# Windowed attention: the queries' inverse norm moved from the rotated queries to the scale of the exponentials, and the copy of the value sums placed between two exponentials

## The chip, the cores and the metric

The kernel runs on one core of one Trainium2 chip. The metric is the device time of one execution in microseconds (us). A core has a matrix engine (TensorE, in profiles PE, with its weight loads as PEld), VectorE (DVE), ScalarE (ACT), GpSimd (POOL) and SyncE (SP), which issues the transfers. The engines run their own instruction streams and meet at semaphores.

## The reference

A decoder block on 32 sequences of 128 tokens of width 128: a small causal self-attention, a cross-attention, and then six layers of windowed attention with an MLP each. Nearly all of the time goes into the six layers, and the change touches only their attention. There, with 16 heads of 64 columns and windows of 32 tokens:

```python
q = l2norm(q) * qs            # l2norm(t) = t / max(|t|, 1e-12), per token and head
k = l2norm(k) * ksc
q = q * cos * scale + rotate_half(q) * sin * scale
k = k * cos * inv + rotate_half(k) * sin * inv
sim = einsum('bhwie,bhwje->bhwij', bq, bk2) * QK_SCALE      # each window sees itself and the one before
sim = where(mask, -finfo.max, sim)
attn = softmax(sim, -1)
out = einsum('bhwij,bhwje->bhwie', attn, bv2)
x = out @ Wo + x
```

Dividing a query by its norm and rotating it commute, since the norm is one number per token and head. So the division may be done before the scores, or to a whole row of scores.

## The kernel before

The layers' attention works in groups of four heads of one sequence: 4 groups for each of 32 sequences, 128 groups a layer, 768 in all. One step of the pipeline (`win_step`, with the step's number j modulo 8) handles several groups at different stages: the projection of group g in step g, the turn of its heads four steps later (`WIN.turn`), its scores and maxima and exponentials five steps later, the division by the row sums six, the sums of values seven, the output product eight steps later. Every engine walks through the same steps by a program of its own order; nothing but semaphores holds them together. Eight steps make the body of a loop on VectorE, ScalarE and GpSimd; the first eleven and the last eight steps of a layer are written out, and TensorE's program is written out as a whole.

One step does this, engine by engine, in program order:

- TensorE (`win_whole_array`, `win_tiles`): the projection of queries and keys (line 737, six products with the values'), the turn of probabilities (797), the turn of the rotated heads (730), the output product (848, waits for `c_sum`), in every fourth step, the one with j % 4 = 3, the turn of a new sequence (714, 715), then the scores (769 and 776, which release `c_scores`) and the value sums (828). The value sums wait for `c_scaled`, the divided probabilities.
- VectorE (`win_step`): by_cos (1561) and by_sin (1569), the two products of the rotation, from the projection; `win_recip` (1601) and `win_scale` (1611), which make prob of the group six steps back; `win_max` (1593), which writes the negated row maxima `top` of the group five steps back; `win_norms` (1576) and `win_clamp` (1586), the squared norms of the step's own group. With j % 4 = 1 it copies a sequence (tok, 1537); with j % 4 = 3 it makes xt_low (1543) and adds to y (1618).
- ScalarE (`win_step`): a copy of values and turned probabilities (1127), the squares (1107, wait for by_sin), a copy of the turned heads (1098), in every fourth step xt_high (1087), the copy of the value sums (1136, releases `c_sum`), and four exponentials, one a head (1116, with `top` as bias and an accumulator for the row sum, which is read out by an instruction of its own; the last releases `c_exp`).
- GpSimd (`win_step`): the addition of by_cos and by_sin (1280); in odd steps the inverse norms of two groups by a power (1288, rnorm); in even steps the scaling of two groups' rotated queries and keys by them (1300, in place, 128x512 each), which releases `c_unit` for TensorE's turn of heads.

SyncE issues the transfers that move value rows between partitions, behind ScalarE's copy of values.

Of the kernel before, what the change touches and what calls it, by code (L numbers as in the profile page):

```python
# [17 lines left out]
ALU = mybir.AluOpType  # L18
# [3 lines left out]
P = 128  # L22
# [128 lines left out]
def build(nc, x_in, ctx_in, a_w, a_m, b_wq, b_bq, b_wk, b_bk, b_wv, b_bv, b_wo, b_bo, wqkv, q_scale, k_scale,  # L151
          wo, ln_g, ln_b, w1, b1, w2, b2, const_d, out):
    with ExitStack() as stack:
# [57 lines left out]
        norm2g = ring("norm2g", 2, [P, 2, 2 * HG])  # L211
        rnorm = ring("rnorm", 2, [P, 2, 2 * HG])
        by_cos = ring("by_cos", 2, [P, 2, HG, DH])
# [157 lines left out]
        c_nrm2g = sem("c_norm2_guarded")  # L371
        c_rn = sem("c_rnorm")
        c_rot = sem("c_rotated")
        c_unit = sem("c_unit")
# [632 lines left out]
        def _(act):  # L1007
# [100 lines left out]

            def win_exponentials(layer, it, j):
                if here(it, j, WIN.exp):  # L1110
                    m = layer * GROUPS + it * STEPS + j - WIN.exp
                    jl = (j - WIN.exp) % STEPS
                    act.wait_ge(c_top, m + 1)
                    for h in range(HG):
                        at = win_ps[jl % 2][:, h // 2, h % 2 * KEYS:(h % 2 + 1) * KEYS]
                        last = nc.scalar.activation(at, at, ACT.Exp, bias=top[jl % 2][:, h:h + 1], accum_out=psum_raw[jl % 2][:, h:h + 1])  # L1116
                    last.then_inc(c_exp, 1)

# [27 lines left out]
            def win_step(layer, it, j):  # L1146
                win_copy_values(layer, it, j)
                win_square(layer, it, j)
                win_copy_heads(layer, it, j)
                win_copy_next(layer, it, j)  # L1150
                win_copy_sums(layer, it, j)
                win_exponentials(layer, it, j)

# [83 lines left out]
        def _(pool):  # L1237
# [44 lines left out]
            def win_rnorm(layer, it, j):  # L1282
                if j % 2 == 1 and here(it, j, 1):
                    g = layer * GROUPS + it * STEPS + j - 1
                    u = layer * UNITS + it * (STEPS // 2) + j // 2
                    pool.wait_ge(c_nrm2g, g + 2)
                    slot = j // 2 % 2
                    nc.gpsimd.tensor_tensor(rnorm[slot][:, :, :].rearrange("t g n -> t (g n)"), norm2g[slot][:, :, :].rearrange("t g n -> t (g n)"),  # L1288
                                            neg_half[:, :], ALU.pow).then_inc(c_rn, 1)

            def win_unit(layer, it, j):
                if j % 2 == 0 and here(it, j, 2):
                    g = layer * GROUPS + it * STEPS + j - 2
                    u = layer * UNITS + it * (STEPS // 2) + j // 2 - 1
                    slot = (j // 2 - 1) % 2
                    pool.wait_ge(c_rn, u + 1)
                    pool.wait_ge(c_rot, g + 2)
                    for i in range(2):
                        at = rotated[(j - 2) % 4 + i][:, :, :, :].rearrange("t a h d -> t (a h) d")
                        nc.gpsimd.tensor_tensor(at, at, rnorm[slot][:, i, :].unsqueeze(2).to_broadcast([P, 2 * HG, DH]), ALU.mult).then_inc(c_unit, 1)  # L1300

# [101 lines left out]
        def _(dve):  # L1403
# [184 lines left out]
            def win_max(layer, it, j):  # L1588
                if here(it, j, WIN.top):
                    m = layer * GROUPS + it * STEPS + j - WIN.top  # L1590
                    slot = (j - WIN.top) % 2
                    dve.wait_ge(c_scores, 2 * m + 2)
                    nc.vector.tensor_reduce(top[slot][:, :].rearrange("q (e i) -> q e i", e=2), win_ps[slot].rearrange("q e (i k) -> q e i k", i=2),  # L1593
                                            AX_X, ALU.max, negate=True).then_inc(c_top, 1)

# [24 lines left out]
            def win_step(layer, it, j):  # L1620
# [3 lines left out]
                win_scale(layer, it, j)  # L1624
                win_max(layer, it, j)
                win_norms(layer, it, j)
                win_clamp(layer, it, j)
# [61 lines left out]
            def drain(layer):  # L1689
                for j in range(WIN_DRAIN):  # L1690
                    win_recip(layer, ENDED, j)
                    win_scale(layer, ENDED, j)
                    win_max(layer, ENDED, j)
                    win_add(layer, ENDED, j)
                    if j == 0:
# [159 lines left out]
```

## Time and profile before

| | us |
|---|---|
| median of 3 runs | 4082.11 (4078.78 to 4083.34) |
| the profiled execution | 4079.09 |
| its span, from the first to the last instruction | 4077.2 |
| busy in it: TensorE / VectorE / ScalarE / GpSimd | 3769.5 / 3329.4 / 3208.0 / 3370.7 |

Six layers follow one another; their attention takes some 452 us each from the sixth step to the last, and the short stretches between hold the drain of the pipeline, the MLP and the filling for the next layer. The granted clock of TensorE is 1.00 in the steady stretches. A busy share is an average: what a piece of work is worth is read from who waits for whom where it stands.

### The profile page before, as it was taken

Reading aid. Unit: us, or ns where it says so; the run is one execution under the profiler, and the core shown is the slowest. Engines: PE = TensorE matmul, PEld = TensorE weight load, DVE = VectorE, ACT = ScalarE, POOL = GpSimd, SP = SyncE. Lnnn points to the kernel's source line nnn. Section 1 sums busy time; section 2 is a strip of 40 time slices with the busy share of each in tenths; the row PEclk is TensorE's granted clock in tenths of the full one; section 3 lists DMA queues with packets and bytes.
Section 4 is the critical chain, followed back from the end, with each engine's and each line's share of the span. In section 5 each row is a group of like instructions: output and inputs, shape, how many; then the busy total and the mean of one; then the engine's idle time right before and its main releaser. Section 6 shows DMA issues by size and latency. Waiting matters only on the chain.

```text
span 4077.2 us, 163553 instructions
## 1 busy us (share of the span) xinstructions
PE 3769.5 (92%) x61792; PEld 3141.1 (77%) x61792; DVE 3329.4 (82%) x8896; ACT 3208.0 (79%) x11601; POOL 3370.7 (83%) x2461
## 2 busy tenths in 40 slices
PE   7998885999989999989999899999899998999997
PEld 5665664888877888868888778888688887788886
DVE  7998887888878888878888788888788887888885
ACT  6888995888866888848888668888488886688883
POOL 4554445999978999959999779999599997799992
PEclk9999997999999999999999999999999999999999
DMA  3000000111112111112111121111121111111111
GB/s 87 0 0 1 0 0 21 39 39 38 37 37 55 38 38 37 41 36 54 38 37 38 35 56 39 36 39 39 37 54 37 37 39 35 41 38 37 39 39 42
DMA packets 302004, 145.50 MB, mean 36 GB/s; under 512 B 83989, under 2 KB 293779, under 8 KB 301459
## 3 DMA queue, kind: packets, MB, share of 16 engines
q1 hardware_dynamic: 301458, 137.25, 13.9%
q8 instruction: 461, 7.55, 0.8%
q14 instruction: 85, 0.69, 0.1%
HBM read 21.85 MB, written 2.10 MB: 6 GB/s over the span
## 4 chain that ended last, share of the span: by engine, by line
PE 62%; DVE 22%; issue 8%; ACT 4%; POOL 3%; DVEq 1%; SPq 0%; DMA 0%; ACTq 0%; POOLq 0%
PE bank L737 18%; PE bank L848 7%; PE pair L828 7%; PE pair L776 7%; PE bank L730 6%; PE pair L769 5%; PE pair L911 4%; PE bank L797 3%; DVE top L1517 3%; DVE by_sin L1569 3%; DVE norm L1576 2%; DVE qk_parts L1492 2%; DVE top L1593 2%; PE bank L714 2%; DVE prob L1611 2%
## 5 line engine op out<-in xcount | busy, mean ns | idle before, releaser
L1288 POOL TENSOR_TENSOR rnorm<-norm2g,neg_half 128x16 f32<-128x16 f32 x384 | 1118.7, 2913 | 28.0 <-DVE norm2g L1586 22.7
L1280 POOL TENSOR_TENSOR rotated<-by_cos,by_sin 128x512 f32<-128x512 f32 x768 | 994.8, 1295 | 41.9 <-DVE by_sin L1569 41.6
L1116 ACT ACTIVATE pair<-pair,top 128x64 f32<-128x64 f32 x3072 | 895.0, 293 | 82.8 <-DVE top L1593 82.8
L1300 POOL TENSOR_TENSOR rotated<-rotated,rnorm 128x512 f32<-128x512 f32 x768 | 788.4, 1051 | 0.5
L737 PE MATMUL bank<-wqkv_high,xt_high 128*128 128x512 f32 (+1 forms) x1536 | 661.7, 431 | 13.2 <-ACT squares L1107 12.1
L1107 ACT ACTIVATE squares<-bank 128x512 f32<-128x512 f32 x768 | 458.7, 597 | 258.5 <-DVE by_sin L1569 217.3
L1116 ACT ACTIVATION_READ_ACCUMULATOR pair<-pair,top 128x1 f32 x3072 | 654.6, 213 | 0.0
L776 PE MATMUL pair<-qk_t 64*32 64x64 f32 (+1 forms) x18432 | 608.7, 217 | 0.0
L1561 DVE TENSOR_TENSOR by_cos<-bank,rot_cos 128x512 f32<-128x512 f32 x768 | 528.3, 688 | 82.7 <-PE bank L737 45.0
L1593 DVE TENSOR_REDUCE top<-pair 128x4 f32<-128x256 f32 x768 | 325.1, 423 | 279.3 <-PE pair L776 274.1
L1576 DVE TENSOR_REDUCE norm<-squares 128x8 f32<-128x512 f32 x768 | 519.2, 676 | 10.8 <-ACT squares L1107 10.1
L737 PE MATMUL bank<-wqkv_low,xt_high 128*128 128x512 f32 (+1 forms) x1536 | 522.5, 340 | 0.0
L1569 DVE TENSOR_TENSOR by_sin<-bank,sin_now 128x512 f32<-128x512 f32 x768 | 522.0, 680 | 0.0
L737 PE MATMUL bank<-wqkv_high,xt_low 128*128 128x512 f32 (+1 forms) x1536 | 521.5, 340 | 0.0
L1270 POOL TENSOR_TENSOR kz_parts<-qk_parts,cst 128x512 fp32r<-128x512 f32 x256 | 266.6, 1041 | 307.2 <-DVE qk_parts L1492 307.2
L1127 ACT ACTIVATE vout_all<-bank 128x512 f32<-128x512 f32 (+1 forms) x810 | 478.2, 590 | 53.6 <-PE bank L737 52.5
L828 PE MATMUL pair<-vout_all 64*64 64x64 f32 x6096 | 432.6, 229 | 87.0 <-issue 42.9
L848 PE MATMUL bank<-wo_sb,prob_t 128*128 128x128 f32 x3072 | 477.8, 279 | 27.0 <-ACT prob_t L1136 22.0
L730 PE MATMUL bank<-cst,rotated 128*128 128x128 f32 x3072 | 463.3, 273 | 0.0
L776 PEld LDWEIGHTS pair<-qk_t 64*32 64x32 f32 (+1 forms) x18432 | 458.0, 116 | 0.0
L1098 ACT ACTIVATE qk_t<-bank 128x512 f32<-128x512 f32 x768 | 455.0, 592 | 1.6 <-PE bank L730 1.6
L848 PEld LDWEIGHTS bank<-wo_sb,prob_t 128*128 128x128 f32 x3072 | 407.9, 193 | 38.3 <-ACT prob_t L1136 23.6
(151 smaller groups left out, 8980.1 us busy)
## 6 DMA issues: line engine op xcount, KB each, us to landing
vmoved<-vout_all SPq DMA_DIRECT2D x1152, 64.0 KB, 2.1
ctx_all<-vout_all SPq DMA_DIRECT2D x384, 64.0 KB, 2.1
wqkv_sb<-in_L_ffn_Wqkv_dram SPq DMA_DIRECT2D x36, 256.0 KB, 3.8
ctx_all<-y SPq DMA_DIRECT2D x48, 128.0 KB
ctx_all<-y SPq DMA_DIRECT2D x48, 127.0 KB
wo_sb<-in_L_ffn_Wo_dram SPq DMA_DIRECT2D x6, 512.0 KB, 10.1
out_dram<-y SPq DMA_DIRECT2D x8, 256.0 KB, 3.5
w_sb<-in_L_ffn_W_dram SPq DMA_DIRECT2D x6, 341.0 KB, 3.3
```

Of the source, the lines that this page charges most:

```text
L730: last = nc.tensor.transpose(heads_ps[:, k * P:(k + 1) * P], flat[:, k * P:(k + 1) * P], ident)
L737: last = nc.tensor.matmul(dst, a[slot][:, :], w[:, which, cols], start=(n == 0), stop=(n == 2))
L776: last = nc.tensor.matmul(win_ps[jl % 2][lower:lower + n, e, i * KEYS:(i + 1) * KEYS], qk_t[jl % 4][rows, q0:q0 + n], qk_t[jl % 4][rows, k ...
L828: last = nc.tensor.matmul(out_ps[e * DH:(e + 1) * DH, lower:lower + width], values_of(j, i, e, n), vout[j][rows, e * P + lower:e * P + low ...
L848: last = nc.tensor.matmul(acc_ps[:, 0:P], prob_t[(j - 1) % 2][:, i, :], wo_sb[:, k * P:(k + 1) * P], start=(k == 0), stop=(k == 2 * NG - 1))
L1116: last = nc.scalar.activation(at, at, ACT.Exp, bias=top[jl % 2][:, h:h + 1], accum_out=psum_raw[jl % 2][:, h:h + 1])
L1280: nc.gpsimd.tensor_tensor(rotated[j % 4][:, :, :, :], by_cos[j % 2][:, :, :, :], by_sin[j % 2][:, :, :, :], ALU.add).then_inc(c_rot, 1)
L1288: nc.gpsimd.tensor_tensor(rnorm[slot][:, :, :].rearrange("t g n -> t (g n)"), norm2g[slot][:, :, :].rearrange("t g n -> t (g n)"), neg_hal ...
L1300: nc.gpsimd.tensor_tensor(at, at, rnorm[slot][:, i, :].unsqueeze(2).to_broadcast([P, 2 * HG, DH]), ALU.mult).then_inc(c_unit, 1)
L1561: nc.vector.tensor_tensor(by_cos[j % 2][:, :, :, :], got, table(rot_cos, layer).unsqueeze(2).to_broadcast([P, 2, HG, DH]), ALU.mult).then_ ...
L1569: nc.vector.tensor_tensor(rows(by_sin[j % 2]), got, rows(sin_now), ALU.mult).then_inc(c_sin, 1)
L1576: nc.vector.tensor_reduce(pair[:, :, 0:1], squares[:, :, :], AX_X, ALU.add).then_inc(c_nrm2, 1)
```

## The change

Four edits belong together.

1. `win_unit` on GpSimd scales only the keys, 128x256 a group in place of 128x512. The rotated queries stay without their inverse norm.
2. The scores of a query are then too large by its norm. `win_max` writes the negated maximum into a new tile, `peak`, and a new instruction on VectorE, `win_top`, multiplies the four numbers of a row with the queries' inverse norms into `top`, which is the exponentials' bias as before. `win_top` waits for `peak` (`c_peak`).
3. The exponentials take the queries' inverse norm as their scale, an operand per partition like the bias. `rnorm` has four buffers in place of two, since it is now read longer.
4. In ScalarE's `win_step` the copy of the value sums stands between the second and the third exponential; before it stood ahead of all four. In the first five steps (`win_copies`) and the drain the order is as before.

```diff
-        rnorm = ring("rnorm", 2, [P, 2, 2 * HG])
+        rnorm = ring("rnorm", 4, [P, 2, 2 * HG])
+        peak = ring("peak", 2, [P, HG])
...
-            def win_exponentials(layer, it, j):
+            def win_exponentials(layer, it, j, heads=range(HG)):
...
-                    for h in range(HG):
+                    for h in heads:
                         at = win_ps[jl % 2][:, h // 2, h % 2 * KEYS:(h % 2 + 1) * KEYS]
-                        last = nc.scalar.activation(at, at, ACT.Exp, bias=top[jl % 2][:, h:h + 1], accum_out=psum_raw[jl % 2][:, h:h + 1])
-                    last.then_inc(c_exp, 1)
+                        q = 2 * (h % 2) + h // 2
+                        last = nc.scalar.activation(at, at, ACT.Exp, bias=top[jl % 2][:, h:h + 1], scale=rnorm[jl // 2][:, jl % 2, q:q + 1],
+                                                    accum_out=psum_raw[jl % 2][:, h:h + 1])
+                    if h == HG - 1:
+                        last.then_inc(c_exp, 1)
...
+                win_exponentials(layer, it, j, range(0, 2))
                 win_copy_sums(layer, it, j)
-                win_exponentials(layer, it, j)
+                win_exponentials(layer, it, j, range(2, HG))
...
-                        at = rotated[(j - 2) % 4 + i][:, :, :, :].rearrange("t a h d -> t (a h) d")
-                        nc.gpsimd.tensor_tensor(at, at, rnorm[slot][:, i, :].unsqueeze(2).to_broadcast([P, 2 * HG, DH]), ALU.mult).then_inc(c_unit, 1)
+                        at = rotated[(j - 2) % 4 + i][:, 1, :, :]
+                        nc.gpsimd.tensor_tensor(at, at, rnorm[slot][:, i, HG:2 * HG].unsqueeze(2).to_broadcast([P, HG, DH]), ALU.mult).then_inc(c_unit, 1)
...
-                    nc.vector.tensor_reduce(top[slot][:, :].rearrange("q (e i) -> q e i", e=2), win_ps[slot].rearrange("q e (i k) -> q e i k", i=2),
-                                            AX_X, ALU.max, negate=True).then_inc(c_top, 1)
+                    nc.vector.tensor_reduce(peak[slot][:, :].rearrange("q (e i) -> q e i", e=2), win_ps[slot].rearrange("q e (i k) -> q e i k", i=2),
+                                            AX_X, ALU.max, negate=True).then_inc(c_peak, 1)
+
+            def win_top(layer, it, j):
+                if here(it, j, WIN.top):
+                    m = layer * GROUPS + it * STEPS + j - WIN.top
+                    jl = (j - WIN.top) % STEPS
+                    dve.wait_ge(c_peak, m + 1)
+                    nc.vector.tensor_tensor(top[jl % 2][:, :].rearrange("q (e i) -> q e i", e=2), peak[jl % 2][:, :].rearrange("q (e i) -> q e i", e=2),
+                                            rnorm[jl // 2][:, jl % 2, 0:HG].rearrange("q (i e) -> q e i", e=2), ALU.mult).then_inc(c_top, 1)
...
                 win_max(layer, it, j)
+                win_top(layer, it, j)
                 win_norms(layer, it, j)
```

VectorE, step 5 of the loop's body, before (the words in brackets are the semaphores that an instruction waits for):

```order
L1561 TENSOR_TENSOR by_cos<-bank,rot_cos 128x512 [waits c_proj]
L1569 TENSOR_TENSOR by_sin<-bank,sin_now 128x512
L1601 RECIPROCAL rsum<-psum_raw 128x4 [waits c_exp]
L1611 TENSOR_TENSOR prob<-pair,rsum 128x256 [waits c_pturn,c_rsum]
L1592 ISA
L1593 TENSOR_REDUCE top<-pair 128x4 [waits c_scores]
L1576 TENSOR_REDUCE norm<-squares 128x8 [waits c_squares_done]
L1586 TENSOR_REDUCE norm2g<-norm 128x8 [waits c_norm2]
```

and the same step after the change:

```order
L1567 TENSOR_TENSOR by_cos<-bank,rot_cos 128x512 [waits c_proj]
L1575 TENSOR_TENSOR by_sin<-bank,sin_now 128x512
L1615 RECIPROCAL rsum<-psum_raw 128x4 [waits c_exp]
L1625 TENSOR_TENSOR prob<-pair,rsum 128x256 [waits c_pturn,c_rsum]
L1598 ISA
L1599 TENSOR_REDUCE peak<-pair 128x4 [waits c_scores]
L1607 TENSOR_TENSOR top<-peak,rnorm 128x4 [waits c_peak]
L1582 TENSOR_REDUCE norm<-squares 128x8 [waits c_squares_done]
L1592 TENSOR_REDUCE norm2g<-norm 128x8 [waits c_norm2]
```

One instruction is new, the product between the maxima and the norm, and it waits for the instruction just ahead of it.

ScalarE, step 1 of the loop's body, before:

```order
L1127 ACTIVATE vout_all<-bank 128x512 [waits c_v_proj]
L1107 ACTIVATE squares<-bank 128x512 [waits c_norm2,c_sin_done]
L1097 REGISTER_ALU
L1098 ACTIVATE qk_t<-bank 128x512 [waits c_heads]
L1136 ACTIVATE prob_t<-pair 128x256 [waits c_value]
L1116 ACTIVATE pair,psum_raw<-pair,top 128x64 [waits c_top]
L1116 ACTIVATE pair,psum_raw<-pair,top 128x64 x3
```

and after:

```order
L1132 ACTIVATE vout_all<-bank 128x512 [waits c_v_proj]
L1109 ACTIVATE squares<-bank 128x512 [waits c_norm2,c_sin_done]
L1099 REGISTER_ALU
L1100 ACTIVATE qk_t<-bank 128x512 [waits c_heads]
L1119 ACTIVATE pair,psum_raw<-pair,top,rnorm 128x64 [waits c_top]
L1119 ACTIVATE pair,psum_raw<-pair,top,rnorm 128x64
L1141 ACTIVATE prob_t<-pair 128x256 [waits c_value]
L1119 ACTIVATE pair,psum_raw<-pair,top,rnorm 128x64 [waits c_top]
L1119 ACTIVATE pair,psum_raw<-pair,top,rnorm 128x64
```

The copy of the value sums (prob_t) went behind two exponentials, and each exponential has rnorm as a further operand.

## Rows read from the trace of the kernel before

**Rows 1.** Busy time by stretch, steady part of layer 2: PE, PEld, DVE, ACT, POOL.
```profile
1273.00:1725.00 452.00, 443.05 (x8592) 379.50 (x8591) 379.36 (x940) 387.48 (x1489) 448.05 (x304) 1.00 0.17 41
```

**Rows 2.** Line 1300, GpSimd's scaling: durations (ns, min/median/max), and who waited for it (us, times).
```profile
L1300 POOL TENSOR_TENSOR rotated<-rotated,rnorm x768: 1032/1047/1110, 705.7 to 3979.2; 128x512 f32<-128x512 f32 x192
...
  PEld bank L730: 0.2, 1
```

**Rows 3.** GpSimd in order of time (start us, us, engine, line), two steps.
```profile
1415.77 2.91 POOL L1288 TENSOR_TENSOR rnorm<-norm2g,neg_half 128x16 f32<-128x16 f32 x1
...
1421.89 1.30 POOL L1280 TENSOR_TENSOR rotated<-by_cos,by_sin 128x512 f32<-128x512 f32 x1
1423.14 2.91 POOL L1288 TENSOR_TENSOR rnorm<-norm2g,neg_half 128x16 f32<-128x16 f32 x1
```

**Rows 4.** The chain that ended last, in order of time (start us, us, what).
```profile
1414.47 0.42 DVE top L1593
...
1417.97 0.55 PE pair L828 x24
```

**Rows 5.** VectorE in order of time; in brackets idle time before, and its releaser.
```profile
1414.47 0.42 DVE L1593 TENSOR_REDUCE top<-pair 128x4 f32<-128x256 f32 x1 [0.81 <-PE pair L776]
1414.81 0.67 DVE L1576 TENSOR_REDUCE norm<-squares 128x8 f32<-128x512 f32 x1
1415.52 0.17 DVE L1586 TENSOR_REDUCE norm2g<-norm 128x8 f32<-128x16 f32 x1
1415.62 0.29 DVE L1543 TENSOR_TENSOR xt_low<-bank,xt_high 128x128 fp32r<-128x128 f32 x1
...
1417.29 0.17 DVE L1601 RECIPROCAL rsum<-psum_raw 128x4 f32<-128x4 f32 x1
1417.49 0.42 DVE L1611 TENSOR_TENSOR prob<-pair,rsum 128x256 f32<-128x256 f32 x1
...
1421.72 0.42 DVE L1593 TENSOR_REDUCE top<-pair 128x4 f32<-128x256 f32 x1 [0.44 <-PE pair L776]
...
1424.40 0.17 DVE L1601 RECIPROCAL rsum<-psum_raw 128x4 f32<-128x4 f32 x1
1424.60 0.42 DVE L1611 TENSOR_TENSOR prob<-pair,rsum 128x256 f32<-128x256 f32 x1
...
1429.20 0.42 DVE L1593 TENSOR_REDUCE top<-pair 128x4 f32<-128x256 f32 x1 [0.81 <-PE pair L776]
```

**Rows 6.** TensorE's weight loads in order of time.
```profile
1416.38 0.53 PEld L848 LDWEIGHTS bank<-wo_sb,prob_t 128*128 128x128 f32 x4
...
1417.96 0.13 PEld L828 LDWEIGHTS pair<-vout_all 64*64 64x64 f32 x1 [0.21 <-DVE prob L1611]
...
1424.69 0.31 PEld L776 LDWEIGHTS pair<-qk_t 64*64 64x64 f32 x8
1425.08 0.13 PEld L828 LDWEIGHTS pair<-vout_all 64*64 64x64 f32 x1
```

**Rows 7.** Line 1280, GpSimd's addition: who waited for it (us, times).
```profile
  DVE by_cos L1561: 5.7, 18
```

**Rows 8.** ScalarE: the last exponential's read-out in a step, and two groups by line.
```profile
1423.43 0.22 ACT L1116 ACTIVATION_READ_ACCUMULATOR pair<-pair,top 128x1 f32 x1
...
L1173 ACT ACTIVATE ctx_all<-pair,mlp_now 128x512 f32<-128x512 f32 x96 | 65.4, 688 | 9.0 <-PE pair L911 6.9
L1161 ACT ACTIVATE rotated<-bank,mlp_now 128x512 f32<-128x512 f32 x48 | 37.5, 781 | 110.9 <-PE bank L887 110.2
```

**Rows 9.** VectorE and GpSimd in order of time, at the start of layer 3.
```profile
1823.07 2.91 POOL L1288 TENSOR_TENSOR rnorm<-norm2g,neg_half 128x16 f32<-128x16 f32 x1 [1.56 <-DVE norm2g L1586]
...
1823.76 0.68 DVE L1644 TENSOR_TENSOR y<-y,b_sb 128x512 f32<-128x512 f32 x1
...
1829.56 0.68 DVE L1644 TENSOR_TENSOR y<-y,b_sb 128x512 f32<-128x512 f32 x1
...
1829.72 1.65 POOL L1280 TENSOR_TENSOR rotated<-by_cos,by_sin 128x512 f32<-128x512 f32 x1
```

More of the change, by code:

```diff
@@ L372, in build @@
         c_rn = sem("c_rnorm")
+        c_peak = sem("c_peak")
         c_rot = sem("c_rotated")
@@ L1286, in win_rnorm @@
                     pool.wait_ge(c_nrm2g, g + 2)
-                    slot = j // 2 % 2
-                    nc.gpsimd.tensor_tensor(rnorm[slot][:, :, :].rearrange("t g n -> t (g n)"), norm2g[slot][:, :, :].rearrange("t g n -> t (g n)"),
+                    slot = j // 2
+                    nc.gpsimd.tensor_tensor(rnorm[slot][:, :, :].rearrange("t g n -> t (g n)"), norm2g[slot % 2][:, :, :].rearrange("t g n -> t (g n)"),
                                             neg_half[:, :], ALU.pow).then_inc(c_rn, 1)
@@ L1294, in win_unit @@
                     u = layer * UNITS + it * (STEPS // 2) + j // 2 - 1
-                    slot = (j // 2 - 1) % 2
+                    slot = (j // 2 - 1) % 4
                     pool.wait_ge(c_rn, u + 1)
@@ L1693, in drain @@
                     win_max(layer, ENDED, j)
+                    win_top(layer, ENDED, j)
                     win_add(layer, ENDED, j)
```

## The prediction

> **What bounds the kernel now.** I read the stretches first. In the steady part of a layer GpSimd is busy 448 of 452 us, TensorE 443, VectorE only 379 and ScalarE 387 [rows 1]. That looks like a kernel held by GpSimd, with TensorE close behind. Who is waited for says something else. TensorE's loads for the head turns (line 730) waited for GpSimd's scaling (line 1300) once, 0.2 us, in the whole execution [rows 2]. GpSimd's four instructions of two steps come round in 7.37 us, from 1415.77 to 1423.14 [rows 3], that is 3.69 us a step. It is full because it is only a little faster than the rest, and nobody stands still for it.
>
> The chain of waits names who is slow: it goes from the maxima (top) through a run of VectorE's work to TensorE's value sums on line 828 [rows 4]. VectorE's own rows show how [rows 5]. Call the steps 0 to 3 by j modulo 4. The top of step 3 starts at 1414.47, after 0.81 us of waiting for scores. Behind it VectorE does norm, norm2g, xt_low, the addition to y, by_cos and by_sin without a break, and prob of step 0 starts at 1417.49 and ends at 1417.91. TensorE loads for step 0's value sums at 1417.96, 0.05 us behind, having stood idle for it [rows 6]. From there TensorE is late instead: the top of step 1 waits 0.44 us for scores and starts at 1421.72; the prob of step 2 ends at 1424.60 + 0.42 = 1425.02; TensorE's loads follow at 1425.08, again 0.05 us behind; and the next top of step 3 starts at 1429.20 [rows 5, 6]. So four steps are one ring of 14.73 us with four legs and no slack in any:
>
> - VectorE, top of step 3 to the sums of step 0: 1417.97 - 1414.47 = 3.50
> - TensorE, those sums to the scores of step 1: 1421.72 - 1417.97 = 3.75
> - VectorE, top of step 1 to the sums of step 2: 1425.08 - 1421.72 = 3.36
> - TensorE, those sums to the scores of step 3: 1429.20 - 1425.08 = 4.12
>
> VectorE is busy 84% of the time and still on the path, since its gaps (before top) lie just where TensorE holds the ring.
>
> **The added multiplication on VectorE.** It stands between top and norm, so in every step, and in both VectorE legs of the ring. No row shows a 4-element product. Its own length: 0.17 us, that of the small instructions norm2g and rsum [rows 5]. It needs the maxima just written, and waits for their semaphore: prob, which waits in that way for rsum, starts 0.03 us after rsum's end (1417.29 + 0.17 to 1417.49). Norm needs nothing of it, and follows as xt_low follows norm2g, 0.10 us after its start (1415.52 to 1415.62). Now norm starts 0.34 us after top (1414.47 to 1414.81). Then it starts 0.42 + 0.03 + 0.10 = 0.55 us after: **0.21 us more** a step. Lower bound: if the wait cost nothing and the product began while the maxima drain, as norm does now, 0.34 + 0.10 - 0.34 = 0.10. Upper bound: if norm followed as late as prob follows rsum's start (0.20), 0.42 + 0.03 + 0.20 - 0.34 = 0.31. I take 0.21, since each of its three pieces has a row of the same kind. Nothing hides it in the two VectorE legs; in the other two steps VectorE's gap and TensorE's wait take it.
>
> Queued behind the waiting product on VectorE are norm, norm2g, the by_cos and by_sin of the next step and prob; TensorE waits for prob, ScalarE for by_sin, GpSimd for norm2g. The exponentials see their bias 0.03 + 0.17 = 0.20 us later.
>
> Sum: 768 groups are 192 rounds of four steps, with two VectorE legs each: 192 x 2 x 0.21 = **+81 us**; by the bounds, +38 to +119. The straight ends of a layer and its drain are counted like the loop.
>
> **GpSimd's scaling is halved.** 256 columns instead of 512. Line 1300 takes 1.047 us for 512 [rows 2], so half of them save at most 0.52 us a group, and over two steps 7.37 us falls to no less than 6.3. Since the ring is 14.73 us per four steps, two rounds of GpSimd (14.74) already just keep pace, and nobody waits, this gives nothing in the steady part. At the start of a layer by_cos does wait for GpSimd's addition, 5.7 us in 18 times altogether [rows 7]; so -6 to 0, and I take half, -3.
>
> **ScalarE's exponentials get a second operand per partition, and the value sums go between the second and the third.** With a bias operand alone 128x512 takes 0.688 us (line 1173), with bias and scale 0.781 (line 1161) [rows 8]: 0.09 us for each exponential, 0.36 a step, if it costs as there. What covers it: the exponentials of step 1 end at 1423.43 + 0.22 = 1423.65, and VectorE's reciprocal that needs them comes at 1424.40 [rows 5, 8]. After the change they start with the top's end plus 0.20, 1421.72 + 0.42 + 0.20 = 1422.34, about where they start now, and take 0.36 us more, plus some 0.28 for the copy that now stands among them: they end near 1424.3, still ahead of a reciprocal that itself moves to 1424.61. Without that cover the excess would enter the same leg. The copy of the sums, moved past two exponentials, ends in step 3 at about 1415.1 + 2 x 0.38 + 0.38 = 1416.25, and TensorE loads its product for line 848 at 1416.38 [rows 6]; were it later, it would first eat the wait for prob that follows. Its queue holds no DMA, so nothing else moves. I take 0; if the cover missed 0.1 us in both legs, it would be 192 x 2 x 0.1 = +38.
>
> **Sum.** The profiled execution took 4079.1 us (span 4077.2), 3 us under the median of 4082.1. 4079 + 81 - 3 = 4157, and 3 us on top for the median: **4160 us**, 2% slower. By the bounds 4114 (38 - 6) to 4201.
>
> **Rivals.**
> - *GpSimd is the bound after all, and the change is faster.* For it: 99% busy [rows 1]. Against it: 0.2 us waited for it [rows 2]. If it set the pace, and the product found VectorE's gaps, the steps would fall to what TensorE needs without its waits for prob: 0.21 us in step 0, and in step 2 the 0.08 us from the end of its score loads (1424.69 + 0.31) to 1425.08 [rows 6]; 192 x 0.29 = 56 us less, 4026. It decides from the point where the ring's VectorE legs have more than 0.21 us of slack; the rows show 0.05. Chance 0.08.
> - *The product meets GpSimd at a shared path to memory.* Both of its operands lie in SBUF, unlike those of the other VectorE instructions of the loop, which read at most one from there. The rows show such a meeting: y<-y,b_sb, with two SBUF operands, starts at 1829.56, and GpSimd's addition, begun at 1829.72, takes 1.65 us [rows 9] in place of the 1.30 of line 1280 elsewhere [rows 3]. The addition to b_sb at 1823.76, inside GpSimd's power (1823.07, 2.91 us), took its 0.68 us like every other. So what counts is whether the product falls into GpSimd's additions and scalings, not into its power. In steps 0 and 2 it would come at about 1418.4, inside the power of 1415.77 + 2.91 [rows 3]: free. In step 1 it comes at 1422.2, and GpSimd's addition stands at 1421.89 to 1423.19 now; with the two scalings shorter by up to 1.05 together it would end near 1422.2, so the product meets its end or just misses it. If it were caught half way, 0.5 us in both legs, 192 x 2 x 0.5 = 192 us more: 4352. Chance 0.13. The Trainium skill, on the page SBUF — State Buffer, section Who interferes with whom, says that a VectorE instruction with two SBUF inputs contends with a GpSimd instruction that reads SBUF, and that whichever comes first blocks the other for its whole length; the row of 1.65 us agrees, and the undisturbed one inside the power doesn't. By that rule taken whole, power included, steps 0 and 2 would be held too.
> - *ScalarE's longer exponentials show.* +38 us, 4198: it decides from the point where they end later than the reciprocal comes, 0.3 us away by the sum above. Chance 0.05.
> - *The product hides.* VectorE is idle 0.81 and 0.44 us before top; if the ring had more slack than the rows say: 4079 to 4085. Chance 0.10.
> - The forecast itself: 0.64.
>
> **How the numbers follow.** The range goes from the forecast's lower bound, 4114, to 4260, some half of the way into the meeting with GpSimd; what it leaves out is faster, unchanged, and the other half of that meeting. A change under 0.2%, 8 us, can't be told from none. Faster 0.08; same 0.09 (the product hides, mostly); slower 0.83.
>
> **What would show it.** Right: norm starts 0.55 us after the maxima; TensorE's idle time before line 828 for prob grows by 0.2 us in steps 0 and 2; four steps take 15.15 us; GpSimd stands idle some 1 us in two steps, before rnorm; the reciprocals still wait for nothing. Wrong: products of well over 0.2 us (a meeting with GpSimd), reciprocals that wait for the exponentials (ScalarE), or a ring that stays at 14.73 (slack that I didn't see).

## The result, and the profile after

The changed kernel takes **4230.5 us** (median of 4 runs, 4227.8 to 4233.0) against 4082.6 before (4078.8 to 4083.3): ratio 1.0364, 95% interval 1.0346 to 1.0382, so 3.6% slower. The forecast was 4160; the range, up to 4260, holds the result, but 70 us of it have no term in the sum.

The page of the profile after: its span, and each engine's busy time.

```profile
span 4230.6 us, 164321 instructions
...
PE 3842.4 (91%) x61792; PEld 3168.4 (75%) x61792; DVE 3528.1 (83%) x9664; ACT 3418.2 (81%) x11601; POOL 3049.2 (72%) x2461
...
PE 50%; DVE 31%; issue 9%; ACT 6%; DMA 2%; DVEq 1%; SPq 1%; POOL 1%; ACTq 0%; POOLq 0%
```

The last line is the chain of waits by engine. The steady stretch that [rows 1] showed before looks like this now (columns: busy time and instructions of PE, PEld, DVE, ACT, POOL; granted clock; DMA):

```profile
1300.00:1700.00 400.00, 379.13 (x7181) 319.77 (x7178) 347.46 (x891) 351.10 (x1240) 333.12 (x255) 1.00 0.16 40
```

GpSimd, full before, is busy 333 of 400 us, 83%, and TensorE has fallen from 98% to 95%. The page's groups by line say who is waited for (busy us, mean ns of one; then the engine's idle time ahead of it, and what ended most of it):

```profile
L1119 ACT ACTIVATE pair<-pair,top,rnorm 128x64 f32<-128x64 f32 x3072 | 1161.5, 378 | 365.6 <-DVE top L1607 357.4
L1294 POOL TENSOR_TENSOR rnorm<-norm2g,neg_half 128x16 f32<-128x16 f32 x384 | 1115.7, 2905 | 385.0 <-DVE norm2g L1592 385.0
...
L850 PE MATMUL bank<-wo_sb,prob_t 128*128 128x128 f32 x3072 | 493.1, 284 | 64.9 <-ACT prob_t L1141 61.0
```

ScalarE stands 357 us before its exponentials for the new product (line 1607), where before the change it stood 83 us for the maxima:

```profile
L1116 ACT ACTIVATE pair<-pair,top 128x64 f32<-128x64 f32 x3072 | 895.0, 293 | 82.8 <-DVE top L1593 82.8
```

TensorE's product of line 850 waits 61 us for ScalarE's copy of the sums (22 before). Not all of this is loss: run 3 below, which has no product, has 202 and 33 us there and nearly the time of before. The product by itself (smallest, median, largest of the 768, in ns):

```profile
L1607 DVE TENSOR_TENSOR top<-peak,rnorm x768: 161/164/1478, 717.3 to 4149.8; 128x4 f32<-128x4 f32 x192
```

Half of them take what the prediction gave them, 0.16 us; one takes nine times as much. Added up, the products last 101 us longer than 768 x 0.161. VectorE in order of time, in the fourth layer, shows where. 2632.90 begins a new turn of the loop over eight steps; the peak of 2634.74 is that of its step 0, that of 2639.19 of step 1, that of 2643.09 of step 2:

```profile
2632.90 0.69 DVE L1567 TENSOR_TENSOR by_cos<-bank,rot_cos 128x512 f32<-128x512 f32 x1 [0.30 <-issue]
2633.51 0.68 DVE L1575 TENSOR_TENSOR by_sin<-bank,sin_now 128x512 f32<-128x512 f32 x1
2634.10 0.17 DVE L1615 RECIPROCAL rsum<-psum_raw 128x4 f32<-128x4 f32 x1
2634.39 0.42 DVE L1625 TENSOR_TENSOR prob<-pair,rsum 128x256 f32<-128x256 f32 x1
2634.74 0.41 DVE L1599 TENSOR_REDUCE peak<-pair 128x4 f32<-128x256 f32 x1
2635.18 1.21 DVE L1607 TENSOR_TENSOR top<-peak,rnorm 128x4 f32<-128x4 f32 x1
2636.31 0.67 DVE L1582 TENSOR_REDUCE norm<-squares 128x8 f32<-128x512 f32 x1
...
2639.19 0.42 DVE L1599 TENSOR_REDUCE peak<-pair 128x4 f32<-128x256 f32 x1
2639.65 0.41 DVE L1607 TENSOR_TENSOR top<-peak,rnorm 128x4 f32<-128x4 f32 x1
...
2643.09 0.42 DVE L1599 TENSOR_REDUCE peak<-pair 128x4 f32<-128x256 f32 x1 [0.15 <-PE pair L778]
2643.55 0.16 DVE L1607 TENSOR_TENSOR top<-peak,rnorm 128x4 f32<-128x4 f32 x1
2643.63 0.68 DVE L1582 TENSOR_REDUCE norm<-squares 128x8 f32<-128x512 f32 x1
```

GpSimd in the same stretch:

```profile
2632.22 2.90 POOL L1294 TENSOR_TENSOR rnorm<-norm2g,neg_half 128x16 f32<-128x16 f32 x1 [1.14 <-DVE norm2g L1592]
2635.09 1.29 POOL L1286 TENSOR_TENSOR rotated<-by_cos,by_sin 128x512 f32<-128x512 f32 x1
2636.33 1.18 POOL L1306 TENSOR_TENSOR rotated<-rotated,rnorm 128x256 f32<-128x256 f32 x2
2638.76 1.27 POOL L1286 TENSOR_TENSOR rotated<-by_cos,by_sin 128x512 f32<-128x512 f32 x1 [1.25 <-DVE by_sin L1575]
```

In step 0 the product starts at 2635.18, 0.09 us after GpSimd's addition (2635.09 to 2636.38), and ends with it, at 2636.39. In step 1 it starts 0.89 us into the addition of 2638.76 and ends at 2640.06, 0.03 behind it. In step 2 it is alone: 0.16 us, and the norm follows the maxima by 2643.63 - 2643.09 = 0.54 us. Counted over the six loops, 60 of 78 products of step 0 take some 1.2 us, those of step 1 0.40 in the median, and those of steps 2 to 7 0.16 to 0.19.

Of the other 18 of step 0, five are the first in the loop of each other layer, with no jump ahead of them, and 13 are those of the third layer. There VectorE comes 0.1 us earlier behind the loop's jump, and the two instructions stand the other way round. VectorE and GpSimd in order of time:

```profile
2055.29 0.41 DVE L1599 TENSOR_REDUCE peak<-pair 128x4 f32<-128x256 f32 x1
2055.74 0.16 DVE L1607 TENSOR_TENSOR top<-peak,rnorm 128x4 f32<-128x4 f32 x1
...
2055.75 1.31 POOL L1286 TENSOR_TENSOR rotated<-by_cos,by_sin 128x512 f32<-128x512 f32 x1
```

The product begins 0.01 us ahead of the addition, takes 0.16 us, and the addition loses 0.02. So the same program has both cases in one run, a tenth of a microsecond apart: eight steps take 30.6 us in that layer and 31.5 in the three after it (medians of the distance between maxima, eight apart).

### The profile page after: what moved, and what is told of

It reads as the page before. It is cut to its first block, busy times and chain, and to the rows that moved or that the text cites. A ratio compares the mean times of both kernels' runs of the same rounds, so it can differ in the third digit from the quotient of the medians.

```text
span 4230.6 us, 164321 instructions
## 1 busy us (share of the span) xinstructions
PE 3842.4 (91%) x61792; PEld 3168.4 (75%) x61792; DVE 3528.1 (83%) x9664; ACT 3418.2 (81%) x11601; POOL 3049.2 (72%) x2461
## 4 chain that ended last, share of the span: by engine, by line
PE 50%; DVE 31%; issue 9%; ACT 6%; DMA 2%; DVEq 1%; SPq 1%; POOL 1%; ACTq 0%; POOLq 0%
PE bank L739 14%; PE bank L850 6%; PE pair L830 6%; PE pair L778 5%; PE bank L732 4%; DVE norm L1582 4%; PE pair L771 4%; PE pair L913 4%; DVE by_cos L1567 3%; DVE peak L1599 3%; DVE top L1523 3%; DVE prob L1625 3%; DVE by_sin L1575 3%; PE bank L799 2%; ACT pair L1119 2%
## 5 line engine op out<-in xcount | busy, mean ns | idle before, releaser
L1119 ACT ACTIVATE pair<-pair,top,rnorm 128x64 f32<-128x64 f32 x3072 | 1161.5, 378 | 365.6 <-DVE top L1607 357.4
L1119 ACT ACTIVATION_READ_ACCUMULATOR pair<-pair,top,rnorm 128x1 f32 x3072 | 626.0, 204 | 0.0
L850 PE MATMUL bank<-wo_sb,prob_t 128*128 128x128 f32 x3072 | 493.1, 284 | 64.9 <-ACT prob_t L1141 61.0
L1599 DVE TENSOR_REDUCE peak<-pair 128x4 f32<-128x256 f32 x768 | 324.3, 422 | 235.6 <-PE pair L778 230.9
L830 PEld LDWEIGHTS pair<-vout_all 64*64 64x64 f32 x6096 | 336.1, 135 | 189.2 <-DVE prob L1625 122.7
L1100 ACT ACTIVATE qk_t<-bank 128x512 f32<-128x512 f32 x768 | 467.2, 608 | 0.0
## 6 DMA issues: line engine op xcount, KB each, us to landing
wo_sb<-in_L_ffn_Wo_dram SPq DMA_DIRECT2D x6, 512.0 KB, 10.1
```

Of the source, the lines that this page charges most:

```text
L830: last = nc.tensor.matmul(out_ps[e * DH:(e + 1) * DH, lower:lower + width], values_of(j, i, e, n), vout[j][rows, e * P + lower:e * P + low ...
L850: last = nc.tensor.matmul(acc_ps[:, 0:P], prob_t[(j - 1) % 2][:, i, :], wo_sb[:, k * P:(k + 1) * P], start=(k == 0), stop=(k == 2 * NG - 1))
```

## The experiments

**Theory A**: the product costs its own 0.2 us a step on the path, and besides it is held by GpSimd's additions where it begins behind one, since both have two operands in SBUF. **Rival B**: ScalarE's longer exponentials are on the path, and the held products lie beside them. **Rival C**: the product of step 0 is long for another reason, such as the jump. Ratios are against the kernel before, run beside each group of runs (medians 4080.5 to 4082.3), so that a difference between runs of two groups is uncertain by some 2 us.

**1. The maxima in PSUM.** They are written there instead of to SBUF, so that the product reads one operand from SBUF; no instruction, wait or order is different.

```
+        peak_ps = [t[:, 2 * P:2 * P + HG] for t in (pair45, pair12)]
-   tensor_reduce(peak[slot] ...   /   tensor_tensor(top ..., peak[jl % 2] ...
+   tensor_reduce(peak_ps[slot] ...   /   tensor_tensor(top ..., peak_ps[jl % 2] ...
```

> The changed kernel, but the maxima (peak) are written to PSUM, so that the product on line 1607 reads one operand from SBUF instead of two; no instruction, wait or order is different. Theory A (the product meets GpSimd): the product of step 0 of the loop (median 1.20 us) and of step 1 (0.40 us) is held by GpSimd's addition since both its operands lie in SBUF; with one of them in PSUM every product takes 0.16 to 0.25 us, and only its own 0.2 us a step stays: 4145 to 4170 us. Rival B (the longer exponentials on ScalarE, 378 ns against 293, are on the path, and the held products lie beside them): at most 20 us are won, 4210 to 4230. Rival C (the product is late for another reason than its operands, such as the loop's jump back): its times stay 1.2 us in step 0, and the time stays at 4230.

**4161.2 us**, ratio 1.0195 (1.0178 to 1.0212). All 768 products are clean (smallest, median, largest in ns):

```profile
L1608 DVE TENSOR_TENSOR top<-pair,rnorm x768: 161/163/164, 717.7 to 4084.3; 128x4 f32<-128x4 f32 x192
```

VectorE and GpSimd in order of time, at the same place of the loop:

```profile
2635.21 0.42 DVE L1600 TENSOR_REDUCE pair<-pair 128x4 f32<-128x256 f32 x1
...
2635.56 1.29 POOL L1287 TENSOR_TENSOR rotated<-by_cos,by_sin 128x512 f32<-128x512 f32 x1
...
2635.67 0.16 DVE L1608 TENSOR_TENSOR top<-pair,rnorm 128x4 f32<-128x4 f32 x1
2635.75 0.68 DVE L1583 TENSOR_REDUCE norm<-squares 128x8 f32<-128x512 f32 x1
```

The product starts 0.11 us after GpSimd's addition, as in the changed kernel, and takes 0.16. B and C fall: the place of the maxima alone is worth 69 us.

**2. The kernel before with the product alone**, the maxima times a tile of ones.

```
-   tensor_reduce(top[slot] ..., negate=True).then_inc(c_top, 1)
+   tensor_reduce(peak[slot] ..., negate=True).then_inc(c_peak, 1)
+   dve.wait_ge(c_peak, m + 1)
+   tensor_tensor(top[slot], peak[slot], ones4, ALU.mult).then_inc(c_top, 1)
```

> The kernel before with only the product added: the maxima go to a buffer of their own, a product with a tile of ones (both operands in SBUF, 128x4) makes the bias from them; exponentials, scaling and copies are as before. Theory A: the product is held by what GpSimd does, and here GpSimd has its full scaling and no gaps, so that an addition or a scaling runs at most products outside the power: in step 1 it would come at 1422.2 with an addition at 1421.89 to 1423.19, about 1 us held in each of two legs at worst, 4230 to 4450. Rival B (ScalarE's exponentials): only the product's 0.2 us, 4140 to 4170, since the exponentials are the old ones. If the other parts of the change (halved scaling, exponentials) matter to where the product falls, the share of held products differs from that of the changed kernel.

**4406.7 us**, ratio 1.0802 (1.0784 to 1.0820): the added product alone is dearer than the whole change. The median product takes 450 ns here:

```profile
L1605 DVE TENSOR_TENSOR top<-peak,ones x768: 161/450/1760, 716.0 to 4326.3; 128x4 f32<-128x4 f32 x192
```

Step 3 shows why (GpSimd and VectorE in order of time):

```profile
2748.78 2.05 POOL L1304 TENSOR_TENSOR rotated<-rotated,rnorm 128x512 f32<-128x512 f32 x2
2750.78 1.29 POOL L1284 TENSOR_TENSOR rotated<-by_cos,by_sin 128x512 f32<-128x512 f32 x1
...
2751.30 0.78 DVE L1605 TENSOR_TENSOR top<-peak,ones 128x4 f32<-128x4 f32 x1
```

Behind two scalings at their full length, 2.05 us, GpSimd's addition is still running when the product comes, and the product ends with it, at 2752.08. With halved scalings (1.18 us) the addition would have begun 0.87 us earlier and been over. So the halved scaling, worth nothing to the path by itself (run 3), seems to spare the changed kernel most of the meetings that its product brings with it: 438 of the 768 products take over 0.2 us here and 169 in the changed kernel, 4407 us against 4230. This is read from the order in the trace; no run undoes the scaling alone beside the product.

**3. The changed kernel without the product.** The exponentials take a bias of 1e-24 from a constant tile, and no maximum is subtracted; the maxima are still taken.

```
-   ACT.Exp, bias=top[jl % 2][:, h:h + 1], scale=rnorm...
+   ACT.Exp, bias=tiny[:, 0, 0:1], scale=rnorm...
-   win_top(layer, it, j)
```

> The changed kernel without the product: the maxima are still taken (on VectorE, with the semaphore that the exponentials wait for), but the exponentials take a bias of 1e-24 from a constant tile instead; their scale stays the norm. No maximum is subtracted. Theory A: all that is lost comes from the product (its own time and the meeting), so that this runs as the kernel before, 4076 to 4090. Rival B: the longer exponentials and the copy among them cost by themselves, 4110 or more. The halved scaling alone would give a little less than before, if GpSimd held anything: below 4070.

**4085.5 us**, ratio 1.0013 (1.0004 to 1.0023). Scale operand, halved scaling and the copy's new place together cost some 4 us; in the loop, the distances between maxima are those of before within 0.02 us for every step. What there is stands at the ends of the layers: the reciprocals, which waited for exponentials 6 times (3.3 us) before, wait 18 times (10.1 us) here.

**4. Without the maxima too.** The exponentials wait for the scores.

```
-   act.wait_ge(c_top, m + 1)
+   act.wait_ge(c_scores, 2 * m + 2)
-   win_max(layer, it, j)
```

> The same without the maxima altogether: the exponentials wait for the scores. No maximum is subtracted (the scores are of normed vectors, so the exponentials stay small). If top stands in both VectorE legs of the ring, with 0.34 us to the norm behind it, 192 x 2 x 0.34 = 131 us less than the run without the product, bounded by TensorE, busy 443 of 452 us: 3960 to 4040. If something else takes the place (ScalarE, whose exponentials then start with the scores, or TensorE at once): 4040 to 4085.

**3973.2 us**, ratio 0.9739 (0.9723 to 0.9755), 2.6% faster than before. The softmax is the same whatever constant is subtracted, and the scores are products of normed vectors, so that the exponentials stay small without it. Of the 131 us that the ring's legs gave, run 4 has 112 against run 3; TensorE is the bound now:

```profile
1300.00:1700.00 400.00, 398.88 (x7942) 345.38 (x7940) 314.45 (x748) 387.93 (x1374) 367.72 (x280) 1.00 0.16 40
```

PE is busy 398.9 of 400 us.

**5 and 6. The maxima in PSUM in step 0 alone, and in all steps but 0.**

```
+   (peak_ps[slot] if j == 0 else peak[slot])      # 5
+   (peak_ps[slot] if j != 0 else peak[slot])      # 6
```

> The changed kernel with the maxima in PSUM in step 0 of the loop alone (one step in eight); the other seven products read both operands from SBUF. In the changed kernel step 0's product takes 1.20 us and step 1's 0.40; with all maxima in PSUM the time was 4161. Theory A: the meeting begins in step 0, where VectorE comes late behind the loop's jump back, and step 1's hold only follows from it; so step 1's products fall to 0.16 us too, and the time is 4160 to 4175. Rival D: step 1 meets the addition by itself; its products stay at 0.4 us, and 0.24 us in some 80 to 96 steps remain: 4180 to 4200.

> The reverse: maxima in PSUM in steps 1 to 7, both operands in SBUF in step 0 alone. Theory A: step 0's product still takes 1.2 us, and most of the 69 us between the changed kernel and the one with all maxima in PSUM stays: 4205 to 4230 (the hold of step 1, 0.24 us in 78 to 96 steps, is all that can be won, 23 us). If the meeting of the other steps mattered as much: 4180 or less.

**4182.7 us** (ratio 1.0251, 1.0234 to 1.0268) and **4195.8 us** (1.0283, 1.0266 to 1.0301). In run 5 the loop is clean but for one product of 0.28 us: step 1's products, still with two operands in SBUF, take 0.16 us as well, and begin 0.01 us after the addition's end, as here in the fourth layer:

```profile
2553.98 1.27 POOL L1287 TENSOR_TENSOR rotated<-by_cos,by_sin 128x512 f32<-128x512 f32 x1 [0.28 <-DVE by_sin L1576]
...
2555.26 0.16 DVE L1608 TENSOR_TENSOR top<-peak,rnorm 128x4 f32<-128x4 f32 x1
```

So their 0.4 us in the changed kernel followed from step 0, as theory A has it. Yet the time lies above A's 4160 to 4175 and in rival D's interval, for a reason that neither had: eight products a layer are still held outside the loop's steady part, in the first nine and the last ten groups. The last one of the fourth layer, with GpSimd's row ahead of it in the order of time:

```profile
2937.84 1.62 POOL L1324 TENSOR_TENSOR w_low<-w_sb,w_high 128x682 fp32r<-128x682 f32 x1
...
2938.02 1.47 DVE L1608 TENSOR_TENSOR top<-peak,rnorm 128x4 f32<-128x4 f32 x1
```

It sits behind the splitting of the next weights. All products of run 5 together last 22 us longer than their shortest, and the time is 4182.7 - 4161.2 = 21.5 us above run 1. Run 6 comes out below A's interval: step 0 alone costs 34.6 us over run 1, from products held for 63 us in all, so that about half of the hold is absorbed. What step 1 is held, 14.4 us in the changed kernel, shows almost whole: 4230.5 - 4195.8 - 21.5 = 13.2. That fits the prediction's ring, where step 1 lies in a leg of VectorE and step 0 in one of TensorE; no run tests it by itself.

**7. The kernel before without the maxima.** It answers run 4. (What was written ahead of it calls the sums' copy behind the exponentials; in the kernel before it stands ahead of them.)

```
-   act.wait_ge(c_top, m + 1)
+   act.wait_ge(c_scores, 2 * m + 2)
-   ACT.Exp, bias=top[jl % 2][:, h:h + 1]
+   ACT.Exp, bias=tiny[:, 0, 0:1]
-   win_max(layer, it, j)
```

> The kernel before (queries scaled by GpSimd, exponentials with a bias alone, the sums' copy behind them) without the maxima: the exponentials wait for the scores and take a bias of 1e-24. It answers the run of the changed kernel without maxima (3973), so the two differ by the change without its product. Theory A (the ring, with GpSimd just behind it): without the maxima the ring is shorter than GpSimd's 7.37 us in two steps, and GpSimd becomes the bound: 29.48 us in eight steps in place of 29.94, 96 times, some 42 us less than before: 4030 to 4060. Rival E (the halved scaling is worth nothing at all, as in the run without the product): 3965 to 3985, like the other.

**4038.5 us**, ratio 0.9900 (0.9883 to 0.9916), 43 us under before, as the 42 by GpSimd's period had it. The steady stretch:

```profile
1300.00:1700.00 400.00, 396.28 (x7744) 338.56 (x7745) 309.46 (x738) 347.74 (x1341) 400.00 (x273) 1.00 0.16 38
```

What TensorE's head turns (line 730) waited for (us, times):

```profile
  POOL rotated L1300: 89.4, 268
```

GpSimd is busy 400.00 of 400 us and is waited for 268 times, where [rows 2] had one wait of 0.2 us.

**8. An instruction in the product's place that needs nothing**: 128x4 from a constant tile, no wait, no semaphore; the exponentials' bias is a constant, as in run 3.

```
-   dve.wait_ge(c_peak, m + 1)
-   tensor_tensor(top ..., peak ..., rnorm ..., ALU.mult).then_inc(c_top, 1)
+   tensor_reduce(top[(j - WIN.top) % 2], tiny[:, 0:HG, :], AX_X, ALU.max)
```

> The changed kernel without the product, and in its place a VectorE instruction of the same size that needs nothing and that nobody needs: 128x4 from 128x8 of a constant tile, with no wait and no semaphore; the maxima themselves release the exponentials, whose bias is 1e-24. It parts the 76 us between the kernel without a product (4085.5) and the one with the product's maxima in PSUM (4161.2) into the instruction and the wait for the maxima. By the prediction's pieces the instruction alone delays the norm by 0.10 us, 192 x 2 x 0.10 = 38: 4115 to 4130. If the wait is what costs: 4085 to 4095; if any instruction in this place costs the whole: 4155 to 4165.

**4103.7 us**, ratio 1.0059 (1.0042 to 1.0076): 18 us over run 3, less than the 38 expected.

```profile
1415.54 0.42 DVE L1599 TENSOR_REDUCE peak<-pair 128x4 f32<-128x256 f32 x1
1415.88 0.15 DVE L1604 TENSOR_REDUCE top<-tiny 128x4 f32<-128x8 f32 x1
1415.94 0.68 DVE L1582 TENSOR_REDUCE norm<-squares 128x8 f32<-128x512 f32 x1
```

The norm starts 0.40 us after the maxima in place of 0.34, so the instruction costs 0.06, not 0.10. In run 1 it starts 0.54 after (2635.21 to 2635.75). Of the product's own 75.7 us (run 1 less run 3) 18 are the instruction, and some 57 go with the wait for the maxima to end. The norm starts 0.14 us later in run 1 than here, and 192 x 2 x 0.14 = 54, so most of the 57 stands in that start; run 8 releases the exponentials earlier too, and no run parts the two.

**9. GpSimd's addition of step 0 waits for the product.**

```
+   if j == 0 and has(it * STEPS + j - WIN.top):
+       pool.wait_ge(c_top, g - WIN.top + 1)
    nc.gpsimd.tensor_tensor(rotated[j % 4], by_cos[j % 2], by_sin[j % 2], ALU.add)
```

> The changed kernel, both operands in SBUF throughout; GpSimd's addition in step 0 of the loop, and there alone, waits until that step's product is done (one more wait in eight steps; no instruction moves on VectorE). In the changed kernel this addition starts 0.10 us ahead of the product and holds it for 1.2 us; in the third layer it starts 0.013 us behind it, and the product takes 0.16 us. Theory A (whichever of the two begins first holds the other): step 0's products take 0.16 us, step 1's too, GpSimd loses some 0.3 us where it has 0.3 to 0.5 us of idle time, and the time is that of the run with the maxima in PSUM in step 0 alone, 4182.7: 4175 to 4195. Rival F (two instructions that overlap are both slowed, whoever begins, or the later addition delays TensorE's head turns): 4200 to 4235.

**4181.1 us**, ratio 1.0242 (1.0225 to 1.0259), the time of run 5 by another way. VectorE's product, then GpSimd:

```profile
2613.22 0.16 DVE L1609 TENSOR_TENSOR top<-peak,rnorm 128x4 f32<-128x4 f32 x1
...
2613.46 1.29 POOL L1288 TENSOR_TENSOR rotated<-by_cos,by_sin 128x512 f32<-128x512 f32 x1 [0.30 <-DVE top L1609]
```

A wait of 0.30 us on GpSimd takes away a hold of 1.0 us (1.20 less 0.16) on VectorE. Rival F falls.

**10 and 11. Two parts of the change undone in run 4**: the scaling at its full width, with the queries normed twice; and the sums' copy ahead of the exponentials.

```
-   at = rotated[...][:, 1, :, :]                       # 10
+   at = rotated[...]  (queries and keys)
-   exponentials 0, 1; copy_sums; exponentials 2, 3     # 11
+   copy_sums; exponentials 0 to 3
```

> The changed kernel without the maxima (3973 us), with GpSimd's scaling back at its full 512 columns; the exponentials keep the norm as their scale, so that the queries are normed twice and the output is another. The kernel before without maxima took 4038, with GpSimd busy all of the time. Theory A (of the change's parts only the halved scaling is worth something there, since GpSimd is the bound): 4030 to 4045. Rival G (the 65 us between those two come from the exponentials' scale or the place of the sums' copy): 3970 to 4000.

> The changed kernel without the maxima, with the copy of the value sums back ahead of the four exponentials, as in the kernel before. The exponentials then start behind that copy (some 0.3 to 0.4 us). Theory A (the place of the copy is worth nothing): 3968 to 3980. Rival H (the exponentials, released by the scores at once, now lie on the path, so that the copy ahead of them costs it up to 0.3 us in each of two legs): up to 192 x 2 x 0.3 = 115 us more, 4000 to 4088.

**4036.6 us** (ratio 0.9892, 0.9876 to 0.9909) and **3977.0 us** (0.9745, 0.9729 to 0.9761). The full width alone gives back run 7's time, with GpSimd again busy all of the time:

```profile
1300.00:1700.00 400.00, 396.21 (x7751) 338.76 (x7748) 309.79 (x737) 381.30 (x1338) 400.00 (x272) 1.00 0.16 38
```

So the halved scaling is worth 63 us as soon as the maxima leave the path, and the place of the copy about nothing: 3977.0 against 3973.2, with intervals that overlap.

## Why the prediction was right in part, and where it failed

The 149 us between the kernel before (4081.4 beside runs 1 to 4) and the changed one come apart so, from the runs' medians:

| | us | from |
|---|---|---|
| the product's own time | 75.7 | run 1 less run 3 |
| products held in the loop | 47.8 | changed kernel less run 5 |
| products held at the layers' ends | 21.5 | run 5 less run 1 |
| the rest of the change | 4.1 | run 3 less before |

- **The ring and its legs: right.** The norm moved by 0.54 - 0.34 = 0.20 us where the prediction had 0.21, and 192 x 2 x 0.20 = 77 where the runs have 75.7. There was no slack in either VectorE leg. In the half of the loop that the prediction read, from step 3 to step 7, four steps take 15.12 us in the changed kernel (median of the distances between maxima; 14.70 before), where 15.15 was foretold. The one piece off is how closely the norm follows the product, 0.08 us instead of 0.10. Without the meeting the sum, 4160, would have stood within 2 us (run 1), in part by luck: the product cost 75.7 us and not 81, and the rest of the change added 4.1 where the sum had -3.
- **GpSimd's halved scaling: right for this kernel.** A scaling fell from 1.047 to 0.613 us, not quite by half, and nothing was gained by itself (run 3), as nobody waited for it. The idle time foretold ahead of rnorm came: 385 us before 384 powers, 1.0 us each.
- **ScalarE: right in the loop.** The exponentials went from 0.29 to 0.38 us (+0.09, as by [rows 8]), and run 3 shows nothing of it in the loop. At the layers' ends, where the reciprocals wait for exponentials, the whole change without its product loses 4 us. The Trainium skill, on the page ScalarE: Activation LUTs, section What ACT_TABLE_LOAD costs, gives about 93 ns for each pointer operand; 289 to 378 ns, run 2 against the changed kernel, agree.
- **The meeting with GpSimd: this step failed.** The sum put it at nothing. The prediction priced it as a rival at 0.13 and wrote: "In steps 0 and 2 it would come at about 1418.4, inside the power of 1415.77 + 2.91 [rows 3]: free." It cost 69 us, two thirds of them by step 0 and what follows from it. [rows 5] are steps 3 to 7 of the loop. The round that they show has no jump back, and I counted it for both halves of the eight steps. In the other half step 0 follows the jump, and the trace of before had it only two microseconds below the last row that I read. GpSimd and VectorE there:

```profile
1430.52 2.91 POOL L1288 TENSOR_TENSOR rnorm<-norm2g,neg_half 128x16 f32<-128x16 f32 x1
...
1431.20 0.69 DVE L1561 TENSOR_TENSOR by_cos<-bank,rot_cos 128x512 f32<-128x512 f32 x1 [0.32 <-issue]
...
1432.41 0.17 DVE L1601 RECIPROCAL rsum<-psum_raw 128x4 f32<-128x4 f32 x1
1432.70 0.42 DVE L1611 TENSOR_TENSOR prob<-pair,rsum 128x256 f32<-128x256 f32 x1
1433.04 0.41 DVE L1593 TENSOR_REDUCE top<-pair 128x4 f32<-128x256 f32 x1
...
1433.38 1.28 POOL L1280 TENSOR_TENSOR rotated<-by_cos,by_sin 128x512 f32<-128x512 f32 x1
```

  The jump costs 0.32 us before by_cos. A product would have come at 1433.04 + 0.41 + 0.03 = 1433.48, and GpSimd's addition starts at 1433.38: 0.10 us too late, which is what the changed kernel shows. The ring was right for the half that was read; in the other half, over the jump, four steps take 16.40 us in the changed kernel against 15.22 before and 15.60 in run 1.

  Step 3 has no place in the prediction's list at all. By [rows 5] its product would come at 1414.47 + 0.42 + 0.03 = 1414.92, and GpSimd's addition was running then:

```profile
1414.41 1.28 POOL L1280 TENSOR_TENSOR rotated<-by_cos,by_sin 128x512 f32<-128x512 f32 x1
```

  Run 2 has this meeting in every turn of the loop. That the changed kernel's step 3 is spared was not foretold, and neither was where the meeting came: the rival had 0.5 us in two legs of the ring, 192 us. So it is partly luck that 4230 lies in a range that was drawn some half of the way to that rival.
- **"The straight ends of a layer and its drain are counted like the loop": wrong for the meeting.** Run 5 puts 21.5 us there, eight held products a layer.
- **In step 1 the product "meets its end or just misses it": right by itself** (run 5: 0.01 us behind), but step 0's delay moved it back into the addition.
- **The rule of the Trainium skill** (SBUF — State Buffer, section Who interferes with whom), which the prediction set against the row inside the power: the runs agree with it for a product that begins inside GpSimd's addition or its split of the weights, and in run 2 inside a scaling. The other way round they show less than a whole length: a product 0.01 us ahead cost the addition 0.02 us, with 0.15 of the product still to run. For the power the prediction's row was right: 312 products of the changed kernel begin inside a power of line 1294, and none takes over 0.166 us. But all of them begin in its last 0.7 us; for its middle there are only rows like the prediction's, 0.69 us into one.

What stays open: why the jump costs 0.1 us less in the third layer than in the others (in the kernel before it costs 0.29 to 0.33 us in all six), and what in the power leaves the path free.

## What to carry to other kernels

A small instruction with two SBUF operands on VectorE can cost far more by its place than by its length: look at what GpSimd is doing at that instant in every step of the loop, the one behind the jump and the straight ends included, and put one operand in PSUM where that can be had (69 us here). An edit that shortens an engine that nobody waits for can be worth nothing until the next edit takes the bound away: the halved scaling gave nothing by itself beside the maxima and 63 us without them. And where the data bound the exponent (scores of normed vectors), the maxima themselves can go: 3973 us beats both kernels.

## What the runs showed of the hardware

- A VectorE product with two operands in SBUF is held by a GpSimd addition that starts before it: one 0.04 us or more behind the addition's start lasts until its end and ends 0.02 to 0.03 us after it (counted over the held products of the changed kernel). One 0.01 us ahead takes 0.16 us. A 128x4 instruction so took up to 1.48 us behind the split of the weights, and one in run 2 took 1.76 us, through a scaling and the addition behind it.
- With one of the two operands in PSUM no product was held (run 1: 161 to 164 ns).
- A hold is not all loss: products of step 0 held for 63 us (run 6) cost 35.
- The product's wait for the instruction just ahead of it on its own engine may cost more than the product: of its 76 us at most 57 go with that wait, and 18 stay for an instruction that waits for nothing (run 8).
